# First group of x in two halves, matmuls on a zeroed tile ahead of it, and a reordered start and hand-over in a two-layer graph kernel

## Chip, cores and metric

The kernel runs on one core of a Trainium2 chip. The metric is the device time of one execution in microseconds (us); the kernel before took 991.57 us, the median of three runs (991.03 to 994.86).

## What is computed

N is 4096 nodes, D is 256 features. Layer 0 is attention masked by the adjacency matrix, layer 1 a normalised graph convolution; each is followed by a residual and a layer norm.

```python
def _L0_gnn_ref(x, adj, weight, bias, node_w, edge_w):
    node_att = softmax(x @ node_w, axis=0)
    h = x @ edge_w
    e = where(adj > 0, h @ h.T, NEG_BIG)
    edge_att = softmax(e, axis=1)
    return adj * (node_att * edge_att) @ (x @ weight) + bias

def _L1_gnn_ref(H, adj_matrix, W, b):
    A = adj_matrix + eye(n)
    d = sum(A, axis=0) ** -0.5
    return tanh((d[:, None] * A * d[None, :] @ H) @ W.T + b)

x = _layernorm(x + _L0_gnn_ref(x, adj, ...))
x = _layernorm(x + _L1_gnn_ref(x, adj, ...))
```

## The kernel before

Every float32 operand of a matmul is split into a high and a low float16 half; a product is three float16 matmuls (high by high, high by low, low by high) per 128 rows of the contraction.

**Start (up to about 60 us).** x is handled in NG = 8 groups of 512 rows, held in `x1`. `load_group(g)` (L249) loads a group. ScalarE's `high_x(g)` (L644) writes its high half, VectorE's `low_x(g)` (L892) the low half, and `transpose_group(g)` on SyncE's DMA queue (L253 high, L256 low) transposes both into `xT[g]`, a part of the tile `M`. `project_h(g)` (L395) makes h with 12 matmuls of 512 columns, `project_support(g)` (L413) makes x @ weight with 24 of 257. TensorE runs h(0), support(0), h(1), support(1) up to group 3, then h(4) to h(7), then the scores of row block 0 (L441), and only then support(4) to support(7). The results are split again by `high_h` (L649), `low_h` (L898), `high_support` (L656) and `low_support` (L907, L911). `high_x(g + 3)` stands behind `high_support(g)` on ScalarE, so the transposes of group 6 wait for TensorE's support(3). The groups share `xs` buffers, NX = 6 of them.

SyncE issues every DMA, in the order of its program: x(0), edge_w, w0, node_w, x(1), then transposes and loads in turn; the first half-row of the adjacency, `A[:, 0, :]` (L299), stands between the transposes of groups 6 and 7, the second (L301) behind those of group 7.

**Row blocks.** There are NB = 32 row blocks of 128 rows. For each, `scores(i)` (L441, 48 matmuls) writes four pieces of 1024 columns into three PSUM pairs `E[0..2]`, so the fourth piece waits until VectorE has read the first. `negate` (L670, ScalarE) turns the adjacency into a mask, `mask_and_max` (L943, VectorE) adds it to the scores and takes the maximum, `exps` (L694) and `high_part` (L704) on ScalarE and `low_part` (L955) on VectorE make the weights in halves, `transpose_piece` (L318) transposes them through the DMA queue into `PT`, and `product(i)` (L454, L456, 64 matmuls of 512 and of 256 columns) multiplies them with the support. `check` (L886, VectorE) tests the adjacency's values and releases `A` for the next load (L267). `to_bytes` (L678) packs two row blocks into `U`, which `store_pair` (L276) writes to a scratch tensor `adj8` in DRAM. scores(i + 1) stands ahead of product(i) on TensorE. Between row blocks 0 and 1, VectorE and ScalarE also have the splits of support(4) to support(7), whose PSUM pairs scores(1) needs: it waits on `sup_split` 15 and 16, which `low_support(7)` gives.

**Hand-over to layer 1 (about 710 to 740 us).** `load_transposed(k)` (L343) reads a pair of row blocks from `adj8` transposed into `AT[k]`, again in `M`. The first stands ahead of the last store, the second behind the four transposed pieces of row block 31. TensorE waits for both (L522, L523) before the first `aggregate_tile` (L499); from there its matmuls follow each other, with `linear` (L491) between.

```python
            for w in range(W):
                transpose_piece(NB - 1, 1, w)
            load_transposed(1, pair_rows(1))
...
            pe.wait_ge(at_loaded[0], 16)
            pe.wait_ge(at_loaded[1], 16)
```

## Time and profile before

| | |
|---|---|
| median of three runs | 991.57 us |
| the profiled execution, whole | 990.88 us |
| its span, first to last instruction | 989.1 us |
| TensorE busy (matmuls) | 957.7 us, 97% |
| VectorE busy | 744.4 us, 75% |
| ScalarE busy | 612.1 us, 62% |
| GpSimd busy | 184.1 us, 19% |
| mean granted TensorE clock | 0.992 |

The profile is of one execution. Busy times are modelled for TensorE, whose matmuls overlap, so 97% says that it seldom waits, not that it runs at its peak. A gap on an engine counts only if what released it lies on the chain that ends last. The whole time is 1.78 us above the span: what lies around the first and the last instruction.

### The profile page before, as it was taken

The numbers are of one execution on the slowest core, as the hardware profiler recorded it, in microseconds if no ns is written. First come the engines' busy times: TensorE is split into PE (matmuls) and PEld (weight loads), VectorE is DVE, ScalarE is ACT, GpSimd is POOL, SyncE is SP. The second block draws the span as 40 slices with busy tenths as digits, with TensorE's granted clock in tenths as the row PEclk, the third lists the DMA queues.
The fourth block names the chain that finished last, engine by engine and source line by source line (L and its number), as shares of the span: only waits on it lengthen the run. The fifth ranks groups of instructions, "written<-read, shape, count | busy, mean of one in ns | idle before, by whom it ended". The sixth has DMA issues, their size and how long they took to land.

```text
span 989.1 us, 17033 instructions
## 1 busy us (share of the span) xinstructions
PE 957.7 (97%) x5248; PEld 511.4 (52%) x5248; DVE 744.4 (75%) x1878; ACT 612.1 (62%) x762; POOL 184.1 (19%) x495
## 2 busy tenths in 40 slices
PE   5899999999999999999999999999989999999996
PEld 3454555555555555555555555555544444444574
DVE  4579898898988989888898888988892444454476
ACT  4477788888888888878788787887861000000010
POOL 1002132331313313143131431313220000000000
PEclk9899999999999999999999999999999999999998
DMA  9939999899989889898898988989892344324401
GB/s 234 237 96 232 201 243 230 241 232 204 243 217 250 224 203 244 218 255 218 204 243 211 256 227 200 243 201 262 187 189 42 89 101 102 78 58 93 101 23 35
DMA packets 372035, 182.13 MB, mean 184 GB/s; under 512 B 352544, under 2 KB 361760, under 8 KB 361760
## 3 DMA queue, kind: packets, MB, share of 16 engines
q1 hardware_dynamic: 372000, 181.70, 76.0%
q8 instruction: 18, 0.29, 0.1%
q14 instruction: 17, 0.14, 0.0%
HBM read 72.35 MB, written 20.97 MB: 94 GB/s over the span
## 4 chain that ended last, share of the span: by engine, by line
PE 84%; DVE 4%; DMA 1%; issue 1%; ACT 0%; SPq 0%; DVEq 0%
PE s_E L441 31%; PE s_O L454 20%; PE s_E L499 19%; PE s_O L456 10%; PE s_E L491 2%; PE s_E L540 2%; DMA s_M<-adj 1%; DVE s_M L955 1%; DVE s_junk L886 1%; DVE s_negs L973 0%; DVE s_nt L1015 0%; SPq L318 0%; DVE s_X L955 0%; DVE s_colsum L968 0%; DVE s_ny L1018 0%
## 5 line engine op out<-in xcount | busy, mean ns | idle before, releaser
L441 PE MATMUL s_E<-s_hT,s_hI 128*128 128x512 f16 x1536 | 339.0, 381 | 3.1 <-DVE s_logits L911 2.6
L454 PE MATMUL s_O<-s_sup,s_PT 128*128 128x512 f16 x1024 | 334.6, 379 | 0.6 <-DMA s_PT<-s_X 0.6
L456 PE MATMUL s_O<-s_sup,s_PT 128*128 128x256 f16 x1024 | 279.1, 273 | 0.0
L441 PEld LDWEIGHTS s_E<-s_hT,s_hI 128*128 128x128 f16 x1536 | 150.7, 98 | 183.2 <-issue 6.1
L499 PE MATMUL s_E<-s_M,s_hT 128*128 128x512 fp8e4 x896 | 197.5, 379 | 2.6 <-DMA s_M<-adj 2.6
L694 ACT ACTIVATE s_M<-s_M,s_negmax 128x1024 f32<-128x1024 f32 x128 | 145.5, 1137 | 53.9 <-DVE s_negmax L950 53.9
L454 PEld LDWEIGHTS s_O<-s_sup,s_PT 128*128 128x128 f16 x1024 | 100.2, 98 | 121.5 <-issue 0.9
L886 DVE SCALAR_TENSOR_TENSOR s_junk<-s_A 128x1024 f16<-128x1024 f32 x128 | 156.8, 1225 | 0.0
L943 DVE CUSTOM_DVE_ANT_0 s_M<-s_E,s_negs 128x1024 f32<-128x1024 f32 x128 | 156.3, 1222 | 0.3 <-issue 0.3
L704 ACT ACTIVATE s_M<-s_M 128x1024 f16<-128x1024 f32 x96 | 101.5, 1057 | 67.4 <-DVE s_M L955 60.0
L499 PEld LDWEIGHTS s_E<-s_M,s_hT 128*128 128x128 f16 x896 | 87.6, 98 | 103.4 <-issue 3.0
L955 DVE SCALAR_TENSOR_TENSOR s_M<-s_M 128x1024 f16<-128x1024 f32 x96 | 124.0, 1291 | 6.1 <-ACT s_M L704 1.1
L670 ACT ACTIVATE s_negs<-s_A 128x1024 bf16<-128x1024 f32 x128 | 127.2, 1041 | 0.4 <-DMA s_A<-in_adj_dram 0.4
L678 ACT ACTIVATE s_U<-s_A 128x2048 uint8<-128x2048 f32 x64 | 121.3, 1897 | 0.0
L818 ACT ACTIVATE s_A<-s_A 128x256 f32<-128x256 f32 x32 | 13.3, 417 | 160.3 <-DVE s_A L1194 160.3
L456 PEld LDWEIGHTS s_O<-s_sup,s_PT 128*128 128x128 f16 x1024 | 100.2, 98 | 14.9
L592 POOL TENSOR_TENSOR s_nt<-s_ny 128x1 f32<-128x1 f32 x96 | 19.3, 201 | 442.6 <-DVE s_ny L999 437.6
L955 DVE SCALAR_TENSOR_TENSOR s_X<-s_M,s_X 128x1024 f16<-128x1024 f32 x32 | 39.2, 1225 | 60.9 <-ACT s_X L704 60.9
L1194 DVE SCALAR_TENSOR_TENSOR s_A<-s_E,s_dunscaled,s_b_sb 128x256 f32<-128x256 f32 x32 | 15.4, 483 | 91.0 <-PE s_E L491 90.6
L596 POOL TENSOR_TENSOR s_nt<-s_nt,s_consts 128x1 f32<-128x1 f32 x96 | 48.4, 504 | 7.7 <-POOL s_nt L594 0.3
L395 PE MATMUL s_E<-s_M,s_X 128*128 128x512 f16 x96 | 25.9, 429 | 14.8 <-DMA s_M<-s_PT 14.8
L581 POOL TENSOR_TENSOR s_x<-s_x,s_b_sb 128x256 f32 (+1 forms) x32 | 39.1, 1223 | 0.1
(129 smaller groups left out, 710.1 us busy)
## 6 DMA issues: line engine op xcount, KB each, us to landing
s_A<-in_adj_dram SPq DMA_DIRECT2D x64, 1024.0 KB, 5.1
adj<-s_U SPq DMA_DIRECT2D x16, 1024.0 KB, 5.0
s_x<-in_x_dram SPq DMA_DIRECT2D x8, 512.0 KB, 4.8
out_dram<-s_A SPq DMA_DIRECT2D x32, 128.0 KB, 1.7
s_PT<-s_M SPq DMA_TRANSPOSE x96, 4.5
s_PT<-s_X SPq DMA_TRANSPOSE x32, 4.4
s_PT<-in_L_gnn_edge_w_dram SPq DMA_DIRECT2D x1, 256.0 KB, 3.8
s_PT<-in_L_gnn_weight_dram SPq DMA_DIRECT2D x1, 256.0 KB, 4.1
```

Source lines behind the costliest of these rows:

```text
L441: last = nc.tensor.matmul(E[w % NE][:, half * CH:(half + 1) * CH], hI[:, b, s, k, :], hT[:, m, k, col:col + CH], start=(n == 0), stop=(n = ...
L454: nc.tensor.matmul(O[b][:, :], PT[:, w, t * P:(t + 1) * P], sup[:, j, :], start=(j == 0), stop=False)
L456: last = nc.tensor.matmul(O[b][:, 0:D], PT[:, w, PC + t * P:PC + (t + 1) * P], sup[:, j, 0:D], start=False, stop=(j == NB - 1))
L499: last = nc.tensor.matmul(HB[b][k], G[:, jj, s * D + k * P:s * D + (k + 1) * P], AT8[:, 2 * b:2 * b + 2, jj * 2 * P:(jj + 1) * 2 * P], sta ...
L596: nc.gpsimd.tensor_tensor(t, t, consts15[:, 0:1], ALU.add).then_inc(newton, 1)
L670: nc.scalar.activation(negs[:, w, :], A[:, w // HW, (w % HW) * PC:(w % HW + 1) * PC], ACT.Copy, bias=NEG_BIG, scale=-NEG_BIG).then_inc(neg ...
L678: nc.scalar.activation(U_lanes[:, h * HALF:(h + 1) * HALF, b], A[:, h, :], ACT.Copy, scale=BYTE_ONE).then_inc(u_ready, 1)
L694: nc.scalar.activation(M[:, b, w * PC:(w + 1) * PC], M[:, b, w * PC:(w + 1) * PC], ACT.Exp, bias=negmax[:, b:b + 1], scale=1.0, accum_out= ...
L704: nc.scalar.activation(HL[b][w][:, 0:PC], M[:, b, w * PC:(w + 1) * PC], ACT.Copy, scale=P_SCALE).then_inc(p_high, 1)
L886: nc.vector.scalar_tensor_tensor(out=junk[:, w % 2, :], in0=a, scalar=1.0, in1=a, op0=ALU.is_equal, op1=ALU.not_equal, accum_out=unequal[: ...
L943: nc.vector.tensor_tensor_reduce(out=M[:, b, w * PC:(w + 1) * PC], in0=E[w % NE], in1=negs[:, w, :], scale=1.0, scalar=-3.0e38, op0=ALU.ad ...
L955: nc.vector.scalar_tensor_tensor(out=HL[b][w][:, PC:2 * PC], in0=M[:, b, w * PC:(w + 1) * PC], scalar=P_SCALE, in1=HL[b][w][:, 0:PC], op0= ...
```

## The change

Seven edits.

1. x(0) is loaded in two halves of two rows of blocks each (semaphores `x_half`, `x_loaded[0]`), with node_w between them; w0 comes before edge_w. High half, low half and transposes of group 0 are done per half (`transpose_first`), so `x_high` and `x_split` count one more from there on.
2. TensorE runs WARM = 16 matmuls of 512 columns on a zeroed tile (`junk`) into `E[1]`, released by a VectorE memset. Then come the first half of support(0), h(0), the second half of support(0), and the groups as before. w0 is split ahead of edge_w.
3. Both loads of the first adjacency row block stand behind the transposes of group 7; the loads of the biases stand behind the transposes of w1.
4. ScalarE: `high_h(7)` stands ahead of `negate(0, 0)`.
5. ScalarE: `high_support(6)` and `high_support(7)` stand one `exps` and one `high_part` earlier.
6. VectorE: `check(1, 0)` and `check(1, 1)` stand behind `low_support(7)` and two `low_part`s.
7. Hand-over: AT[1] is loaded in two halves. The first stands ahead of the transposed pieces of row block 31, the second behind them; TensorE waits for the second only at jj = 16 of 32.

```diff
+            def transpose_first(half):
+                signal = xt_half if half == 0 else xt_loaded[0]
+                done, cols = half + 1, slice(half * CH, (half + 1) * CH)
+                sp.wait_ge(x_high, done)
+                sp.dma_start_transpose(xT[0][:, 0, 2 * half:2 * half + 2, :, :].rearrange("p r k n -> p (r k) n"),
+                                       xs[0][:, 0, cols]).then_inc(signal, 16)
+                sp.wait_ge(x_split, done)
...
-            load_group(0)
-            sp.dma_start(edge_sb, edge_w.rearrange("(k p) d -> p k d", p=P)).then_inc(w_loaded, 16)
...
+            for r in range(0, GR, 2):
+                sp.dma_start(x1[:, r:r + 2, :], x_rows[:, r:r + 2, :]).then_inc(x_loaded[0] if r else x_half, 16)
+                if r == 0:
+                    sp.dma_start(w0n[:, :, D:D + 1], node_w.rearrange("(k p) d -> p k d", p=P),
+                                 allow_slow_non_contiguous=True).then_inc(w0_loaded, 16)
+            sp.dma_start(w0n[:, :, 0:D], w0.rearrange("(k p) d -> p k d", p=P)).then_inc(w0_loaded, 16)
+            sp.dma_start(edge_sb, edge_w.rearrange("(k p) d -> p k d", p=P)).then_inc(edge_loaded, 16)
             load_group(1)
-            transpose_group(0)
+            for half in range(2):
+                transpose_first(half)
...
             transpose_group(6)
-            sp.dma_start(A[:, 0, :], adj_halves[0, 0]).then_inc(a_loaded[0], 16)
             transpose_group(7)
-            sp.dma_start(A[:, 1, :], adj_halves[0, 1]).then_inc(a_loaded[1], 16)
...
+            for h in range(2):
+                sp.dma_start(A[:, h, :], adj_halves[0, h]).then_inc(a_loaded[h], 16)
...
             store_pair(NB - 1, pair_rows(NB // 2 - 1))
+            load_transposed_half(1, 0, at_half)
             for w in range(W):
                 transpose_piece(NB - 1, 1, w)
-            load_transposed(1, pair_rows(1))
+            load_transposed_half(1, 1, at_loaded[1])
...
+            pe.wait_ge(warm_ready, 1)
+            for _ in range(WARM):
+                nc.tensor.matmul(E[1][:, 0:CH], junk[:, 0, 0:P], junk[:, 0, 0:CH], start=True, stop=True)
+            pe.wait_ge(w_split, 1)
+            pe.wait_ge(xt_half, 32)
+            project_support(0, range(1))
             pe.wait_ge(w_split, 2)
-            for g in range(NG // 2):
+            project_h(0)
+            project_support(0, range(1, 2))
+            for g in range(1, NG // 2):
...
             pe.wait_ge(at_loaded[0], 16)
-            pe.wait_ge(at_loaded[1], 16)
+            pe.wait_ge(at_half, 16)
             for jj in range(NB):
+                if jj == NB // 2:
+                    pe.wait_ge(at_loaded[1], 16)
                 pe.wait_ge(g_split, jj + 1)
...
             high_h(6)
+            high_h(7)
             for g in range(2, 6):
                 act.wait_ge(xt_loaded[g], 32)
             act.wait_ge(a_loaded[0], 16)
             negate(0, 0, first=True)
-            high_h(7)
...
             high_support(5)
+            high_support(6)
             exps(0, 0, 2)
-            high_support(6)
+            high_support(7)
             high_part(0, 0, 1)
             exps(0, 0, 3)
-            high_support(7)
             high_part(0, 0, 2)
...
+            nc.vector.memset(junk[:, 0, 0:CH], 0.0).then_inc(warm_ready, 1)
...
             low_support(6)
-            check(1, 0)
             low_support(7)
             low_part(0, 0, 1)
+            check(1, 0)
+            low_part(0, 0, 2)
             check(1, 1)
-            low_part(0, 0, 2)
             low_part(0, 0, 3)
```

## Rows read from the trace of the kernel before

**Rows 1.** The page: the chain that ended last, shares of the span by engine.

```profile
PE 84%; DVE 4%; DMA 1%; issue 1%; ACT 0%; SPq 0%; DVEq 0%
```

**Rows 2.** Waits of TensorE: who waited for whom, us in total, times, longest.

```profile
PE s_E L395 <- DMA s_M<-s_PT: 14.8, 3, 10.7
PE s_E L499 <- DMA s_M<-adj: 2.6, 1, 2.6
PE s_E L441 <- DVE s_logits L911: 2.6, 1, 2.6
...
PE s_E L441 <- DVE s_piecemax L943: 0.5, 1, 0.5
```

**Rows 3.** Timeline from the start: start us, us, engine, line, operation [idle before <-releaser].

```profile
4.24 1.06 ACT L644 ACTIVATE s_PT<-s_x 128x1024 f16<-128x1024 f32 x1 [2.23 <-DMA s_x<-in_x_dram]
...
10.67 4.23 PE L395 MATMUL s_E<-s_M,s_X 128*128 128x512 f16 x12 [10.67 <-DMA s_M<-s_PT]
...
17.40 2.75 PE L395 MATMUL s_E<-s_M,s_X 128*128 128x512 f16 x12
```

**Rows 4.** Line L256 alone, its second transpose, issued at 11.8 us: time from issue to landing.

```profile
DMA to landing us min/median/max: 5.1/5.1/5.1
```

**Rows 5.** Timeline from 33 to 54 us.

```profile
34.92 1.23 SPq L253 DMA_TRANSPOSE s_M<-s_PT  x1
...
37.59 0.58 SPq L299 DMA_DIRECT2D s_A<-in_adj_dram  x1
...
39.38 2.76 PE L395 MATMUL s_E<-s_M,s_X 128*128 128x512 f16 x12 [0.88 <-DMA s_M<-s_PT]
39.49 3.88 SPq L256 DMA_TRANSPOSE s_M<-s_PT  x1
...
43.65 1.06 ACT L670 ACTIVATE s_negs<-s_A 128x1024 bf16<-128x1024 f32 x1 [0.45 <-DMA s_A<-in_adj_dram]
...
45.42 5.30 PE L395 MATMUL s_E<-s_M,s_X 128*128 128x512 f16 x12 [3.27 <-DMA s_M<-s_PT]
...
53.84 1.23 DVE L943 CUSTOM_DVE_ANT_0 s_M<-s_E,s_negs 128x1024 f32<-128x1024 f32 x1
```

**Rows 6.** Stretches: us, busy of PE PEld DVE ACT POOL, granted clock, DMA share, GB/s.

```profile
35.00:36.00 1.00, 1.00 (x7) 0.43 (x5) 1.00 (x1) 1.00 (x2) 0.00 (x0) 1.00 0.02 3
...
42.00:43.00 1.00, 0.15 (x1) 0.00 (x0) 0.00 (x0) 0.82 (x1) 0.00 (x0) 1.00 0.96 329
46.00:50.00 4.00, 4.00 (x11) 1.36 (x9) 0.00 (x0) 0.00 (x0) 0.00 (x0) 0.50 1.08 317
```

**Rows 7.** Timeline from 68 to 106 us.

```profile
75.11 12.21 PE L441 MATMUL s_E<-s_hT,s_hI 128*128 128x512 f16 x48 [2.57 <-DVE s_logits L911]
...
106.01 2.76 PE L441 MATMUL s_E<-s_hT,s_hI 128*128 128x512 f16 x12 [0.52 <-DVE s_piecemax L943]
```

**Rows 8.** The same on VectorE, 72 to 83 us.

```profile
72.73 1.21 DVE L886 SCALAR_TENSOR_TENSOR s_junk<-s_A 128x1024 f16<-128x1024 f32 x1
...
81.39 0.18 DVE L1079 TENSOR_REDUCE s_small<-s_logits 128x1 f32<-128x32 f32 x1
...
82.36 1.22 DVE L943 CUSTOM_DVE_ANT_0 s_M<-s_E,s_negs 128x1024 f32<-128x1024 f32 x1
```

**Rows 9.** VectorE in one stretch: us, busy (x), granted clock, DMA share, GB/s.

```profile
82.30:106.00 23.70, 23.43 (x43) 1.00 1.00 239
```

**Rows 10.** Timeline of the hand-over, SyncE's DMA queue, then TensorE.

```profile
717.19 1.85 SPq L318 DMA_TRANSPOSE s_PT<-s_X  x1
...
721.79 0.38 PE L454 MATMUL s_O<-s_sup,s_PT 128*128 128x512 f16 x1 [0.58 <-DMA s_PT<-s_X]
...
735.79 33.83 PE L499 MATMUL s_E<-s_M,s_hT 128*128 128x512 fp8e4 x156 [2.65 <-DMA s_M<-adj]
```

**Rows 11.** Landing of the last piece (L318, issued 724.2) and of AT[1] (L343, issued 726.9).

```profile
DMA to landing us min/median/max: 5.6/5.6/5.6
...
DMA to landing us min/median/max: 8.6/8.6/8.6
```

More of the change, by code:

```diff
@@ L147, in split_path @@
               for g in range(NG)]
+        WARM = 16
         NE = 3
@@ L163, in split_path @@
         LIN = [E[2][:, b * CH:b * CH + D] for b in range(2)]
-        w_loaded = sem("w_loaded")
+        w0_loaded = sem("w0_loaded")
+        edge_loaded = sem("edge_loaded")
+        w1_loaded = sem("w1_loaded")
         b_loaded = [sem(f"b_loaded{i}") for i in range(2)]
         x_loaded = [sem(f"x_loaded{g}") for g in range(NG)]
+        x_half = sem("x_half")
+        xt_half = sem("xt_half")
+        warm_ready = sem("warm_ready")
         xt_loaded = [sem(f"xt_loaded{g}") for g in range(NG)]
@@ L171, in split_path @@
         a_loaded = [sem(f"a_loaded{i}") for i in range(2)]
+        at_half = sem("at_half")
         u_stored = sem("u_stored")
@@ L249, in load_group @@
                 sp.dma_start(x1[:, g * GR:(g + 1) * GR, :], x_groups[g]).then_inc(x_loaded[g], 16)
+            def transpose_first(half):
[5 more added lines that the diff above has]
+                sp.wait_ge(x_split, done)
+                sp.dma_start_transpose(xT[0][:, 1, 2 * half:2 * half + 2, :, :].rearrange("p r k n -> p (r k) n"),
+                                       xs[0][:, 1, cols]).then_inc(signal, 16)
             def transpose_group(g):
-                sp.wait_ge(x_high, g + 1)
+                sp.wait_ge(x_high, g + 2)
                 sp.dma_start_transpose(xT[g][:, 0, :, :, :].rearrange("p r k n -> p (r k) n"), xs[g % NX][:, 0, :]
                                        ).then_inc(xt_loaded[g], 16)
-                sp.wait_ge(x_split, g + 1)
+                sp.wait_ge(x_split, g + 2)
                 sp.dma_start_transpose(xT[g][:, 1, :, :, :].rearrange("p r k n -> p (r k) n"), xs[g % NX][:, 1, :]
@@ L308, in _ @@
                                        ).then_inc(wt_loaded, 16)
+            for b, (dest, source) in enumerate(((b0_sb, b0), (b1_sb, b1))):
+                sp.dma_start(dest[:, :], bass.AP(source.tensor, source.offset, [[0, P], [1, D]])
+                             ).then_inc(b_loaded[b], 16)
             for h in range(2):
@@ L344, in load_transposed, with load_transposed_half @@
                                        ).then_inc(at_loaded[k], 16)
+            def load_transposed_half(k, h, signal):
+                sp.dma_start_transpose(AT[:, k, h * HALF:(h + 1) * HALF].rearrange("p (t r) -> p t r", r=P),
+                                       adj8[k * P:(k + 1) * P, h * HALF:(h + 1) * HALF]).then_inc(signal, 16)
             for w in range(W):
@@ L397, in project_h, with project_support @@
                 last.then_inc(h_ready, 1)
-            def project_support(g):
-                for half in range(2):
+            def project_support(g, halves=range(2)):
+                for half in halves:
                     m = 2 * g + half
@@ L616, in _ @@
             pool.wait_ge(b_loaded[1], 16)
[L617 removed]
+            pool.wait_ge(x_split, NG + 1)
             add_bias(0)
@@ L641, in high_x @@
                 act.wait_ge(x_loaded[g], 16)
+                if g == NX:
+                    act.wait_ge(xt_half, 32)
                 if g >= NX:
@@ L726, in high_g @@
                                          ).then_inc(g_high, 1)
-            high_x(0)
-            act.wait_ge(w_loaded, 48)
+            for half in range(2):
+                act.wait_ge(x_loaded[0] if half else x_half, 16)
+                nc.scalar.activation(xs[0][:, 0, half * CH:(half + 1) * CH],
+                                     x1[:, 2 * half:2 * half + 2, :].rearrange("p r d -> p (r d)"),
+                                     ACT.Copy, scale=X_SCALE).then_inc(x_high, 1)
+            act.wait_ge(w0_loaded, 32)
+            nc.scalar.activation(w0n16[:, 0, :, :], w0n, ACT.Copy, scale=W0_SCALE).then_inc(w_high, 1)
+            act.wait_ge(edge_loaded, 16)
             nc.scalar.activation(edge16[:, 0, :, :], edge_sb, ACT.Copy, scale=EDGE_SCALE).then_inc(w_high, 1)
-            nc.scalar.activation(w0n16[:, 0, :, :], w0n, ACT.Copy, scale=W0_SCALE).then_inc(w_high, 1)
             high_x(1)
@@ L912, in low_support @@
                                             1.0 / (X_SCALE * W0_SCALE), None, ALU.mult).then_inc(sup_split, 1)
-            low_x(0)
-            for n, (halves, whole, scale) in enumerate(((edge16, edge_sb, EDGE_SCALE), (w0n16, w0n, W0_SCALE))):
+            nc.vector.memset(junk[:, 0, 0:CH], 0.0).then_inc(warm_ready, 1)
+            for half in range(2):
+                cols = slice(half * CH, (half + 1) * CH)
+                dve.wait_ge(x_high, half + 1)
+                nc.vector.scalar_tensor_tensor(
+                    out=xs[0][:, 1, cols], in0=x1[:, 2 * half:2 * half + 2, :].rearrange("p r d -> p (r d)"),
+                    scalar=X_SCALE, in1=xs[0][:, 0, cols], op0=ALU.mult, op1=ALU.subtract).then_inc(x_split, 1)
+            for n, (halves, whole, scale) in enumerate(((w0n16, w0n, W0_SCALE), (edge16, edge_sb, EDGE_SCALE))):
                 dve.wait_ge(w_high, n + 1)
```

13 lines of the change are left out of this document (3 added, 10 removed).

## The prediction

> **What bounds the kernel now.** I read the chain that ended last first: TensorE holds 84% of it [rows 1]. So what matters is when TensorE stands still or runs slowly, and its list of waits is the second view. It is short [rows 2]: 14.8 us for transposes of x at the start, 2.6 us for AT[1] at the hand-over, 2.6 us for `low_support` between row blocks 0 and 1, 0.5 us for a mask. The row blocks of layer 0 and the groups of layer 1 hold no other waits worth naming and the change doesn't touch them, so three places are to be worked out.
>
> *Start.* The first real matmul comes at 10.67 us, and 12 matmuls take 4.23 us where the same 12 later take 2.75 [rows 3]: 0.43 us each for the first ones against 0.22, TensorE's clock at 1.2 against 2.4 GHz. From h(1) on TensorE runs without a break until h(6) waits 0.88 and h(7) 3.27 us for their transposes, and h(7), after that pause, is slow again, 5.30 us [rows 5], at a granted clock of 0.50 [rows 6]. Behind it come the scores, and the first mask starts at 53.84 [rows 5].
>
> *Between row blocks 0 and 1.* TensorE stands for 2.57 us until 75.11 and then needs 12.21 us for 48 matmuls [rows 7], slow at first. But it isn't the last there: VectorE is busy 23.43 of the 23.70 us from 82.3 to 106.0 [rows 9], and TensorE waits for its mask at 106.01 [rows 7]. So what counts up to 106 us is the start of VectorE's unbroken stretch, the mask at 82.36 [rows 8].
>
> *Hand-over.* TensorE waits 0.58 us for the first transposed piece of row block 31, and 2.65 us for AT[1] [rows 10].
>
> **The change part by part.**
>
> *Earlier start, halves and zero matmuls (edits 1 and 2).* Group 1's low half is issued at 11.79 and lands 5.1 us later [rows 4], at 16.9, and h(1) starts at 17.40 [rows 3]. With the change h(0) and support(0) can be done by about 14.5: they start when group 0 has landed, at about 10.6 as before, since the queue is full of the same bytes ahead of it, and need 2.6 us for h(0) at the fast clock and 1.3 for the half of support(0) that is left. Then TensorE waits for group 1, which stands behind the same loads. The gain is thus not the 1.5 us of the clock (4.23 less 2.75) and the halves together, but what h(1) has of slack, 17.40 less 16.9 = 0.5 us. Even without the zero matmuls h(0) would end in time, so I cost them at nothing: 16 by 0.43 = 6.9 us from about 1.2 us on end by 8.1, and group 0's first half can't be there before. What covers them is the wait of 10.7 us; if it were gone they would cost what of them lies beyond. The bounds of this part are 0 (group 3 or another lands just in time and takes it back) and 1.2 us (the queue's pause below). I take 0.5. It counts only because group 6's transposes stand behind ScalarE's work on support(3): they are issued at 34.92, and the DMA engines are all but idle just after (share 0.02) [rows 5, 6].
>
> *Adjacency load behind group 7 (edit 3).* It is issued at 37.59 with group 7's transposes behind it [rows 5]. It moves 1.05 MB, which at the 329 GB/s of its stretch [rows 6] is 3.2 us. Group 7 now lands at 45.4 - 3.2 - 0.5 = 41.7, h(6) ends at about 41.3, so there is no pause and h(7) runs fast. The first mask needs h(7), then 12 matmuls of the scores, then 0.2 us. Before: 53.84 - 45.42 = 8.4 us. Now 2.6 + 2.6 + 0.2 = 5.4 us. The mask starts at 41.7 + 5.4 = 47.1, which is 6.7 us earlier.
> Who waits for what was moved: the mask needs `negate(0, 0)`, and that needs the adjacency. It is issued some 2 us before group 7 has landed and its data follow it directly, 41.7 + 3.2 = 44.9, up to 1 us later with the landing's own delay; ScalarE does `high_h(7)` first (edit 4), until about 45.7, and negates by 46.9. That is 0.2 us ahead of the scores, a thin cover: each us beyond is paid in full. `high_h(7)` no longer stands behind an adjacency that is late, or the second piece of the scores would pay. The biases are read much later and cost nothing.
>
> *Splits of the support ahead of checks (edits 5 and 6).* Two checks of 1.21 us, from 72.73 on [rows 8], stand between the splits and the weights on VectorE, while ScalarE waits for VectorE and the other way round. I replayed both engines with the durations of the trace: `high_support(7)` can end at 72.9 (TensorE is done with its last pair at 75.11 - 2.57 = 72.5 [rows 7]), `low_support(7)` at 74.1, `low_part(1)` at 75.25, `low_part(3)` at 79.85. The reduction that begins at 81.39 then begins 1.5 us earlier, and the mask of 82.36 with it [rows 8]. TensorE's pause shrinks from 2.57 to about 1.1 us and its clock may stay up, but it will have to wait for VectorE at the fourth piece of scores(1) and of scores(2), so nothing beyond the 1.5 comes of that. Bounds: 0 (the saved time is spent at another hand-over of the two engines) and 2.4 (one check per start and end). I take 1.5.
>
> *Hand-over (edit 7).* TensorE no longer waits 2.65 us, but half of AT[1] now stands ahead of the transposed pieces. AT[1] lands at 726.9 + 8.6 = 735.5, the last piece at 724.2 + 5.6 = 729.8 [rows 11], so the queue spends 5.7 us on it and 2.85 on a half. The first piece, issued at 717.19, is on TensorE at 721.79 [rows 10], 4.6 us that show a queue still busy with the last store; so most of the 2.85 is added, I take 2.4, and the piece is there at 724.2. The others follow at the queue's pace and aren't the last. Product(31) ends 2.4 us later, at 735.5, and layer 1 starts then. Against 735.79 that is 0.2 to 0.3 us; I take 0.2. Bounds: the whole 2.65 as a gain, if the half slips into pauses of the queue, and a loss of 2.5, if the half takes more than that or the clock falls.
>
> The sum: 6.7 + 1.5 + 0.2 = 8.4 us. From the profiled execution, 990.88 - 8.4 = 982.5. That execution is 0.7 us below the median of the runs, so I predict **983.2 us**.
>
> **A rule that speaks against it.** The first load of x, 512 KB, was issued at 0.73 us and ScalarE had it at 4.24 [rows 3]. "DMA: Bandwidth & Descriptors" of the Trainium skill, section "Rules for kernel authors", advises to coalesce many small transfers into one large, and its section on the anatomy of one DMA gives a fixed cost of about 2.0 us for each. By that the four transfers that the change adds would cost 8 us if each paid it in line, an estimate by that page. The trace agrees with the size for one transfer (1.9 us, worked out below), not with its being paid in line (below too).
>
> **The rivals.**
>
> *The clock falls in a new pause.* TensorE now pauses 2.4 us between 14.5 and 16.9 and some 3.0 us (0.58 + 2.4) ahead of product(31). Rows speak both ways: after 3.27 us it was slow [rows 5], after 2.57 too [rows 7], after 2.65 it was not [rows 10], 156 matmuls in 33.83 us, 0.217 each. The price at product(31) is that of h(7), 5.30 less 2.76 = 2.5 us. 983.2 + 2.5 = 985.7. At h(1) the same 2.5 less the 0.5 of slack would reach group 6 and cost about 2 as well.
>
> *The adjacency becomes the wait.* If SyncE is held at group 7's last transpose as now (until 39.49 + 3.88 = 43.4 [rows 5]) and the load needs some 5.9 us after that, it lands at 49.3 and the mask starts at 50.4, 3.4 us earlier instead of 6.7. 983.2 + 3.3 = 986.5. Against it: what held SyncE there was the adjacency itself in the queue.
>
> *The hand-over gains in full.* The half finds room in the queue: 983.2 - 2.5 = 980.7.
>
> *The gain is given back.* TensorE starts its row blocks earlier, but VectorE has no room until 106 us [rows 9], and were it full beyond that, TensorE would wait again in each block. At most the 8.2 us of the first three parts could go so, which would be 991.4, and this is also the rival that the edits don't do what they say. Against it: TensorE shows no wait for a mask after 106 us.
>
> *Each added transfer pays its fixed part in line* (the other side). A fixed part shows in the first load: 3.5 us from issue to use, of which 512 KB at 329 GB/s are 1.6, so 1.9 us fixed [rows 3, 6]. If the queue were held by it, the three added ahead of group 7 cost 5.7 us; the one at the hand-over costs 1.9, makes TensorE's pause there 4.9 us and brings the slow clock's 2.5. Then 983.2 + 5.7 + 1.9 + 2.5 = 993.3, slower by 0.2%. It decides from about 1.5 us for each transfer on. Against it: AT[1] landed 5.7 us after the last piece though it was issued when that was under way [rows 11], and 1.05 MB in 5.7 us leaves no room for much beside data. With a fixed part twice as long, the same mechanism gives 983.2 + 11.4 + 3.8 + 2.5 = 1000.9.
>
> **How the numbers follow.** What this kernel's measurement can tell from no change is about 0.5%, 5 us: faster means below 986.6. I give the forecast 0.46 (its own range, from the bounds above taken together, 981.3 to 985.2), the fallen clock 0.22, the late adjacency 0.08, the full hand-over 0.11, the gain given back in part or whole 0.09, the fixed parts 0.04 (half of it beyond 996.5). The forecast, the clock and the full hand-over are faster, and half of the late adjacency: 0.83. Slower by over 0.5%: 0.02. Left for within 0.5%: 0.15. The range reaches from 980.3 to 987.2: it takes in all but the given back gain, the fixed parts and the ends of the others, 0.8.
>
> **What would show it.** In the new profile: h(1) within 0.6 us of group 1's landing near 16.5 to 16.9, with a pause before it; matmuls of h(0) at 0.22 us each; no pause over 1 us between h(6) and h(7), and h(7) in 2.8 us; the first mask near 47.1; the last low half of row block 0 and the mask of row block 1 some 8.2 us ahead of before, at about 74.2; the fourth piece of scores(2) still waiting for a mask; and at the hand-over a wait ahead of product(31) of about 3 us in place of the one ahead of layer 1, layer 1 starting 8.4 us earlier, near 727.4. The prediction is wrong if the adjacency lands behind 46 us, if VectorE's stretch still begins where it did relative to the first mask, or if product(31) is slow.

## The result, and the profile after

The changed kernel took 985.22 us, the median of four runs (985.16 to 986.17); the kernel before took 991.30 beside it. The ratio is 0.9931, with a 95% interval of 0.9911 to 0.9951: 6.1 us less where 8.1 were predicted. The profiled execution took 985.16 us with a span of 983.3, against 989.1. The stretches below are read from that execution: 5.8 us of its span went, 8.4 were forecast.

TensorE's waits, who waited for whom, us in total, times, longest, of the changed kernel, answer to [rows 2]:

```profile
PE s_O L438 <- DMA s_M<-s_PT: 3.6, 1, 3.6
PE s_O L487 <- DMA s_PT<-s_X: 2.9, 1, 2.9
PE s_E L474 <- DVE s_piecemax L991: 2.1, 2, 1.3
...
PE s_E L474 <- DVE s_logits L953: 1.1, 1, 1.1
PE s_E L420 <- DMA s_M<-s_PT: 0.9, 2, 0.5
```

The wait for AT[1] is gone; in its place stands one of 2.9 us for the first transposed piece of row block 31. The waits for transposes of x are short now, but there are more of them. The timeline, start us, us, engine, line, operation [idle before <-releaser], answers to [rows 3] up to 30 us and to [rows 5] behind:

```profile
1.19 5.00 PE L444 MATMUL s_E<-s_junk 128*128 128x512 f16 x16 [1.19 <-DVE s_junk L956]
...
8.17 1.26 SPq L265 DMA_TRANSPOSE s_M<-s_PT  x1
...
9.48 1.13 SPq L256 DMA_DIRECT2D s_x<-in_x_dram  x2
...
9.80 1.80 PE L438 MATMUL s_O<-s_PT,s_M 128*128 128x257 f16 x12 [3.61 <-DMA s_M<-s_PT]
...
11.40 4.16 PE L420 MATMUL s_E<-s_M,s_X 128*128 128x512 f16 x12
...
11.94 3.43 SPq L273 DMA_TRANSPOSE s_M<-s_PT  x1
...
17.42 2.76 PE L420 MATMUL s_E<-s_M,s_X 128*128 128x512 f16 x12 [0.53 <-DMA s_M<-s_PT]
...
28.35 2.76 PE L420 MATMUL s_E<-s_M,s_X 128*128 128x512 f16 x12 [0.25 <-DMA s_M<-s_negs]
...
36.84 2.76 PE L420 MATMUL s_E<-s_M,s_X 128*128 128x512 f16 x12 [0.48 <-DMA s_M<-s_U]
...
40.01 5.39 PE L420 MATMUL s_E<-s_M,s_X 128*128 128x512 f16 x24 [0.41 <-DMA s_M<-s_PT]
...
45.24 10.52 PE L474 MATMUL s_E<-s_hT,s_hI 128*128 128x512 f16 x48
...
46.63 2.00 ACT L707 ACTIVATE s_negs<-s_A 128x1024 bf16<-128x1024 f32 x2 [0.17 <-DMA s_A<-in_adj_dram]
...
48.19 1.23 DVE L991 CUSTOM_DVE_ANT_0 s_M<-s_E,s_negs 128x1024 f32<-128x1024 f32 x1
```

The 16 zero matmuls end at 6.19; after 3.61 us of pause h(0) is slow again, 4.16 us. h(1) starts at 17.42, as before. h(6) and h(7) are one stretch of 24 matmuls at the fast clock, 5.39 us, where they took 2.76 and 5.30 with 3.27 us between them. The first mask starts at 48.19, 5.65 us earlier. Row block 1, answering to [rows 7] and [rows 8]:

```profile
67.99 7.93 PE L474 MATMUL s_E<-s_hT,s_hI 128*128 128x512 f16 x36 [1.10 <-DVE s_logits L953]
...
74.35 0.18 DVE L1127 TENSOR_REDUCE s_small<-s_logits 128x1 f32<-128x32 f32 x1
...
98.90 2.76 PE L474 MATMUL s_E<-s_hT,s_hI 128*128 128x512 f16 x12 [1.28 <-DVE s_piecemax L991]
```

The fourth piece of scores(2) starts 7.11 us earlier, still on VectorE's word. And the hand-over, answering to [rows 10], with two of the pairs of matmuls behind the pause:

```profile
707.42 4.81 SPq L367 DMA_TRANSPOSE s_M<-adj  x1
712.42 1.99 SPq L338 DMA_TRANSPOSE s_PT<-s_X  x1
...
717.03 0.38 PE L487 MATMUL s_O<-s_sup,s_PT 128*128 128x512 f16 x1 [2.93 <-DMA s_PT<-s_X]
...
718.59 0.63 PE L487 MATMUL s_O<-s_sup,s_PT 128*128 128x512 f16 x1
719.02 0.42 PE L489 MATMUL s_O<-s_sup,s_PT 128*128 128x256 f16 x1
...
729.91 10.31 PE L532 MATMUL s_E<-s_M,s_hT 128*128 128x512 fp8e4 x47
```

A pair takes 0.64 us (718.59 to 719.23) where it takes 0.33 at the fast clock. Two stretches of that row block (us, busy of PE PEld DVE ACT POOL, granted clock, DMA share, GB/s):

```profile
717.00:718.00 1.00, 0.97 (x5) 0.53 (x6) 1.00 (x1) 0.00 (x0) 0.00 (x0) 0.69 1.17 217
...
720.00:721.00 1.00, 1.00 (x6) 0.44 (x5) 0.63 (x5) 0.00 (x0) 0.58 (x3) 0.60 1.09 196
```

The clock fell within the first of them, after TensorE had started again at 717.03, and was up again before the end of the second; between them it was 0.50. From the first matmul of product(31) to layer 1 it is 12.9 us; before, 721.79 to 733.14 were 11.35. Layer 1 starts only 5.88 us earlier: 1.2 of the 7.11 us are given back.

### The profile page after: what moved, and what is told of

It is laid out like the page before. It is cut to its first block, busy times and chain, and to the rows that moved or that the text cites. A ratio compares the mean times of both kernels' runs of the same rounds, so it can differ in the third digit from the quotient of the medians.

```text
span 983.3 us, 17074 instructions
## 1 busy us (share of the span) xinstructions
PE 960.4 (98%) x5264; PEld 512.5 (52%) x5264; DVE 744.6 (76%) x1880; ACT 612.3 (62%) x763; POOL 184.4 (19%) x495
## 4 chain that ended last, share of the span: by engine, by line
PE 86%; DVE 3%; DMA 1%; issue 1%; ACT 0%; DVEq 0%; SPq 0%
PE s_E L474 31%; PE s_O L487 21%; PE s_E L532 19%; PE s_O L489 11%; PE s_E L524 2%; PE s_E L575 2%; DMA s_PT<-s_X 0%; DVE s_M L1003 0%; DMA s_PT<-s_M 0%; DVE s_nt L1063 0%; DVE s_X L1003 0%; DVE s_junk L928 0%; DVE s_colsum L1016 0%; DVE s_ny L1066 0%; DVE s_y L1252 0%
## 5 line engine op out<-in xcount | busy, mean ns | idle before, releaser
L1016 DVE TENSOR_TENSOR s_colsum<-s_colsum,s_U 128x4096 uint16<-128x4096 uint16 x16 | 36.7, 2293 | 1.4
```

## The experiments

All twelve in one table: where the profiled execution of each kernel had h(1) and the first mask started, the fourth piece of scores(2), TensorE's pause ahead of product(31), the start of layer 1 and the pause ahead of it, and the span. The last columns are the median of the timed runs and the ratio to the kernel before, with its interval. Each ratio is to the kernel before as timed beside that kernel: its median was 991.30 for the row "changed", 992.75 for undo7 to e3456, 992.08 for only34 to only12 and 992.43 for the last four. So medians compare only within such a group, and ratios between groups.

| kernel | h(1) | mask | scores(2) | pause | layer 1 | pause | span | median | ratio |
|---|---|---|---|---|---|---|---|---|---|
| before | 17.40 | 53.84 | 106.01 | 0.58 | 735.79 | 2.65 | 989.1 | 991.30 | 1 |
| changed | 17.42 | 48.19 | 98.90 | 2.93 | 729.91 | 0 | 983.3 | 985.22 | 0.9931 [0.9911, 0.9951] |
| undo7 | 17.43 | 48.16 | 98.98 | 0.78 | 728.72 | 2.08 | 983.6 | 983.65 | 0.9909 [0.9893, 0.9926] |
| fill7 | 17.15 | 47.67 | 98.47 | 0.65 | 728.34 | 0 | 981.5 | 983.84 | 0.9923 [0.9907, 0.9938] |
| warm32 | 17.44 | 49.13 | 99.91 | 3.71 | 731.70 | 0 | 985.0 | 986.81 | 0.9947 [0.9931, 0.9962] |
| e3456 | 17.82 | 48.14 | 98.91 | 0.55 | 728.72 | 2.70 | 983.4 | 985.28 | 0.9925 [0.9908, 0.9942] |
| only34 | 18.77 | 49.13 | 101.29 | 0.75 | 731.43 | 2.82 | 984.6 | 987.25 | 0.9954 [0.9939, 0.9969] |
| only56 | 18.39 | 53.58 | 104.34 | 0.68 | 735.11 | 3.53 | 990.4 | 990.18 | 0.9983 [0.9970, 0.9997] |
| only7 | 19.00 | 54.28 | 106.44 | 3.38 | 736.22 | 0 | 989.5 | 991.40 | 0.9996 [0.9984, 1.0008] |
| only12 | 18.37 | 55.53 | 107.70 | 0.77 | 737.31 | 1.94 | 990.7 | 991.91 | 0.9995 [0.9983, 1.0008] |
| after_again | 17.66 | 47.99 | 98.68 | 3.00 | 729.71 | 0 | 983.1 | 984.75 | 0.9929 [0.9917, 0.9941] |
| warm0 | 18.28 | 48.65 | 99.42 | 0.64 | 729.21 | 2.59 | 984.5 | 986.73 | 0.9947 [0.9934, 0.9960] |
| whole_t | 18.02 | 48.51 | 99.22 | 0.64 | 727.91 | 1.25 | 981.4 | 984.27 | 0.9924 [0.9911, 0.9938] |
| fill_l1 | 17.49 | 47.97 | 98.74 | 0.62 | 728.16 | 0.19 | 981.8 | 984.53 | 0.9926 [0.9913, 0.9939] |

Single runs of the kernel before lie between 990.1 and 994.9 us, 4.8 us apart, in 50 runs; the four of the first group alone are 4.0 us apart.

**undo7: edit 7 undone.**

```diff
-            load_transposed_half(1, 0, at_half)
             for w in range(W):
                 transpose_piece(NB - 1, 1, w)
-            load_transposed_half(1, 1, at_loaded[1])
+            load_transposed(1, pair_rows(1))
...
-            pe.wait_ge(at_half, 16)
+            pe.wait_ge(at_loaded[1], 16)
             for jj in range(NB):
-                if jj == NB // 2:
-                    pe.wait_ge(at_loaded[1], 16)
```

> The changed kernel with edit 7 alone undone: AT[1] is one load again, behind the four transposed pieces of row block 31, and TensorE waits for all of it. Theory (the half of AT[1] ahead of the pieces costs more than it gives, because TensorE's pause ahead of product(31) grows from 0.6 to 2.9 us and lets its clock fall): the pause is 0.6 us again, the matmuls of product(31) take 0.38 and 0.27 us from the first on, layer 1 starts about 1.3 us earlier than in the changed kernel (near 728.6 us), and the time is about 983.9 us. Rival (edit 7 gives the 2.65 us of the wait for AT[1] and the loss lies elsewhere): the time is 986 us or more.

The pause ahead of product(31) is 0.78 us again and layer 1 starts at 728.72, 1.2 us earlier, as expected. The profiled execution ends no earlier for it, though: 983.6 against 983.3. The row shows why, and the stretches behind it (us, busy of PE PEld DVE ACT POOL, granted clock, DMA share, GB/s):

```profile
728.72 5.52 PE L530 MATMUL s_E<-s_M,s_hT 128*128 128x512 fp8e4 x17 [2.08 <-DMA s_M<-adj]
```

```profile
730.00:732.00 2.00, 2.00 (x6) 0.73 (x5) 2.00 (x6) 2.00 (x6) 1.61 (x6) 0.50 1.28 291
732.00:734.00 2.00, 2.00 (x8) 0.78 (x7) 2.00 (x6) 2.00 (x6) 1.61 (x6) 0.77 0.71 130
```

Here the clock fell at the other pause, ahead of layer 1: 17 matmuls in 5.52 us, 0.32 each. This execution, 985.40 us, is also the slowest of the kernel's four; the others took 982.48 to 983.68. The ratio is 0.2% below the changed kernel's, but the intervals of the two overlap.

**fill7: 11 matmuls that nobody reads ahead of product(31).**

```diff
             product(NB - 2, 0)
+            pe.wait_ge(e_masked, W * (NB - 1) + 2)
+            pe.wait_ge(a_checked, W * NB)
+            for _ in range(11):
+                nc.tensor.matmul(E[1][:, 0:CH], junk[:, 0, 0:P], junk[:, 0, 0:CH], start=True, stop=True)
             product(NB - 1, 1, with_degrees=True)
```

> The changed kernel with 11 matmuls of 512 columns on the spare tile ahead of product(31), whose results are not read: TensorE works through its pause of 2.9 us there instead of standing still. Theory (the clock falls because TensorE stands still): the pause shrinks to about 0.6 us, product(31) runs at 0.33 us for each pair of matmuls from its start, and the time is about 1.6 us lower than the changed kernel's, 983.6 us. Rival (the pairs are slow for another reason, such as the reads of PT against the DMA engines' writes): they stay slow and the time stays at 985.2 us.

```profile
713.51 2.54 PE L520 MATMUL s_E<-s_junk 128*128 128x512 f16 x11
716.70 0.38 PE L487 MATMUL s_O<-s_sup,s_PT 128*128 128x512 f16 x1 [0.65 <-DMA s_PT<-s_X]
...
717.02 0.38 PE L487 MATMUL s_O<-s_sup,s_PT 128*128 128x512 f16 x1
```

```profile
717.00:718.00 1.00, 1.00 (x9) 0.60 (x8) 1.00 (x2) 0.00 (x0) 0.00 (x0) 1.00 1.15 201
```

With the data as late as in the changed kernel, product(31) runs at the fast clock from its first pair on: 716.70 to 728.34 are 11.6 us, 1.2 less than in the changed kernel. The DMA engines were as busy as there (share 1.15 against 1.17), and the granted clock is 1.00 where it was 0.69: the slow pairs were slow by the clock, and the rival falls. That filling the pause is what kept the clock up is one execution against three of four without it, since only7 below kept the clock after a pause of 3.38 us. From the fourth piece of scores(2) to the end this kernel needs 883.0 us, the changed one 884.4.

**warm32: 32 zero matmuls.**

```diff
-        WARM = 16
+        WARM = 32
```

> The changed kernel with 32 instead of 16 matmuls on the zeroed tile, so that TensorE works until about 9.6 us, when the first half of group 0 lands. Theory (h(1) waits for group 1's transposes, so what comes ahead of it is hidden): support(0) and h(0) now run at the fast clock, h(0) in about 2.75 us where it took 4.16, TensorE's wait ahead of h(1) grows from 0.5 to about 2 us, and the time stays at 985.2 us within 0.3. Rival (the fast clock at the start is worth its 1.4 us): 983.8 us.

```profile
1.19 9.38 PE L444 MATMUL s_E<-s_junk 128*128 128x512 f16 x32 [1.19 <-DVE s_junk L956]
...
11.73 2.75 PE L420 MATMUL s_E<-s_M,s_X 128*128 128x512 f16 x12
17.44 2.76 PE L420 MATMUL s_E<-s_M,s_X 128*128 128x512 f16 x12 [1.63 <-DMA s_M<-s_PT]
23.81 2.76 PE L420 MATMUL s_E<-s_M,s_X 128*128 128x512 f16 x12 [0.95 <-DMA s_M<-s_negs]
```

h(0) takes 2.75 us, 1.4 less, and h(1) starts at 17.44 all the same behind a longer wait: what is gained ahead of h(1) is hidden by group 1's landing. The rest missed: group 2 landed over a microsecond later than in the changed kernel, h(2) waited 0.95 us, and the ratio was 0.9947 against 0.9931, with intervals that overlap. Why group 2 is late here stays open.

**e3456: the kernel before with edits 3 to 6 alone.** Its diff is those of only34 and only56, below, together.

> The kernel before with edits 3 to 6 alone: adjacency loads behind the transposes of group 7, high_h(7) ahead of negate(0, 0), splits of the support ahead of the checks. No halves of x, no zero matmuls, no divided AT[1]. Theory (edits 1 and 2 gain nothing and delay the transposes by about 0.5 us, edit 7 costs 1.3 us): h(7) runs fast, the first mask starts at about 47.6 us, the time is about 983.4 us, the lowest of the four. Rival (the early start is worth something downstream): no lower than the kernel with edit 7 alone undone, or higher by up to 1 us.

The first mask starts at 48.14, as in the changed kernel, and the span is the same within 0.1 us. That much fits the theory that edits 1, 2 and 7 together give nothing. But it isn't the lowest of the four, and the mask came 0.5 us later than expected: 985.28 against 983.65 for the kernel that has edits 1 and 2 as well, with runs from 983.36 to 986.14 against 982.48 to 985.40. The runs overlap, and the rival (the early start is worth something) is not excluded. warm0 below separates the zero matmuls from the halves.

**only34: edits 3 and 4 alone.**

```diff
             transpose_group(6)
-            sp.dma_start(A[:, 0, :], adj_halves[0, 0]).then_inc(a_loaded[0], 16)
             transpose_group(7)
-            sp.dma_start(A[:, 1, :], adj_halves[0, 1]).then_inc(a_loaded[1], 16)
+            for h in range(2):
+                sp.dma_start(A[:, h, :], adj_halves[0, h]).then_inc(a_loaded[h], 16)
...
             high_h(6)
+            high_h(7)
...
             negate(0, 0, first=True)
-            high_h(7)
```

The loads of the biases stand behind the transposes of w1, as in edit 3.

> The kernel before with edits 3 and 4 alone: both adjacency loads behind the transposes of group 7, high_h(7) ahead of negate(0, 0). Theory (this is where nearly all of the gain lies): group 7 lands near 42.6 us instead of 45.4, h(7) follows h(6) without a pause and takes 2.75 us instead of 5.30, the first mask starts at about 48.2 us instead of 53.84, and TensorE still pauses 2.6 us ahead of scores(1). Time 5.6 us below before, 985.7 us if before is 991.3; 1.5 us more in executions in which the clock falls at the hand-over. Rival (without the splits moved, VectorE gives the gain back): less than 4 us.

```profile
18.77 2.75 PE L395 MATMUL s_E<-s_M,s_X 128*128 128x512 f16 x12
...
40.86 5.47 PE L395 MATMUL s_E<-s_M,s_X 128*128 128x512 f16 x24 [0.99 <-DMA s_M<-s_PT]
```

The pause ahead of h(7) is gone and its clock is up. By the ratio the time fell by 4.6 us, with an interval of 3.1 to 6.1, where 5.6 were expected; the profiled execution had h(1) only at 18.77. From h(1) to the first mask it took 30.36 us. Over all kernels with these edits that stretch is 30.3 to 30.8 us (warm32: 31.7), over the four without 35.2 to 37.2. The difference of the means, warm32 left out, is 5.5 us. Part of it varies: from h(7) to the mask, before and only12 needed 8.4 us, only56 and only7 7.2, as the clock came up sooner after the pause. Which of edits 3 and 4 gives how much is not shown, since neither ran without the other. The rival of less than 4 us lies within the interval of the time, but not its reason: VectorE's stretch from the mask to scores(2), 52.16 us, is as long as before.

**only56: edits 5 and 6 alone.**

```diff
             high_support(5)
-            exps(0, 0, 2)
             high_support(6)
+            exps(0, 0, 2)
+            high_support(7)
             high_part(0, 0, 1)
             exps(0, 0, 3)
-            high_support(7)
...
             low_support(6)
-            check(1, 0)
             low_support(7)
             low_part(0, 0, 1)
-            check(1, 1)
+            check(1, 0)
             low_part(0, 0, 2)
+            check(1, 1)
```

> The kernel before with edits 5 and 6 alone: the splits of support(6) and support(7) ahead of the checks and one exps and high_part. Theory: the reduction over the logits starts 1.4 us earlier, near 80.0 us, TensorE's pause ahead of scores(1) shrinks from 2.6 to 1.1 us, and since VectorE works without a pause up to the fourth piece of scores(2), the time falls by just 1.4 us, to 989.9 if before is 991.3. Rival (the pause of TensorE and its slow clock after it are what counts): 3 us or more.

```profile
73.38 3.40 PE L441 MATMUL s_E<-s_hT,s_hI 128*128 128x512 f16 x15 [1.10 <-DVE s_logits L911]
```

The same place in only7, which has neither of the two edits:

```profile
75.54 7.93 PE L447 MATMUL s_E<-s_hT,s_hI 128*128 128x512 f16 x36 [2.57 <-DVE s_logits L919]
```

The pause is 1.10 us as expected, and from the first mask to the fourth piece of scores(2) it took 50.76 us. This is the steadiest number of the study: 52.16 or 52.17 in the four kernels without these edits, 50.69 to 50.82 in the ten with them. So they are worth 1.4 us; the time fell by 1.7, with an interval of 0.3 to 3.0. The rival's 3 us stands only at the interval's end, and only7 speaks against its reason: there TensorE paused 2.57 us ahead of scores(1) as before but its clock stayed up, 36 matmuls in 7.93 us, and the stretch took 52.16 us all the same. TensorE's slow clock behind that pause is not what counts.

**only7: edit 7 alone.**

```diff
+            load_transposed_half(1, 0, at_half)
             for w in range(W):
                 transpose_piece(NB - 1, 1, w)
-            load_transposed(1, pair_rows(1))
+            load_transposed_half(1, 1, at_loaded[1])
...
-            pe.wait_ge(at_loaded[1], 16)
+            pe.wait_ge(at_half, 16)
             for jj in range(NB):
+                if jj == NB // 2:
+                    pe.wait_ge(at_loaded[1], 16)
```

> The kernel before with edit 7 alone: AT[1] in two halves, the first ahead of the transposed pieces of row block 31. Theory (the half delays those pieces): TensorE's pause ahead of product(31) grows from 0.6 to 2.9 us, the clock falls and costs 1.6 us there, the wait for AT[1] is gone, and layer 1 starts 1.3 us later than before, near 737.1 us; the time is 0 to 1.3 us above before (nothing or less where the clock falls before too). Rival (what made the pause in the changed kernel was its being earlier): a gain of 2.6 us.

```profile
725.02 0.38 PE L460 MATMUL s_O<-s_sup,s_PT 128*128 128x512 f16 x1 [3.38 <-DMA s_PT<-s_X]
725.24 0.27 PE L462 MATMUL s_O<-s_sup,s_PT 128*128 128x256 f16 x1
725.35 0.38 PE L460 MATMUL s_O<-s_sup,s_PT 128*128 128x512 f16 x1
```

The pause grew to 3.38 us and the wait for AT[1] went, but the clock stayed up here, against the theory; layer 1 took over at 736.22 and not near 737.1. The time is that of before, 0.9996: the rival of a gain of 2.6 us falls.

**only12: edits 1 and 2 alone.**

```diff
-            load_group(0)
+            for r in range(0, GR, 2):
+                sp.dma_start(x1[:, r:r + 2, :], x_rows[:, r:r + 2, :]).then_inc(x_loaded[0] if r else x_half, 16)
...
-            transpose_group(0)
+            for half in range(2):
+                transpose_first(half)
...
+            pe.wait_ge(warm_ready, 1)
+            for _ in range(WARM):
+                nc.tensor.matmul(E[1][:, 0:CH], junk[:, 0, 0:P], junk[:, 0, 0:CH], start=True, stop=True)
```

> The kernel before with edits 1 and 2 alone: x(0) loaded, split and transposed in two halves, 16 matmuls on a zeroed tile ahead of them. Theory (h(1) waits for group 1's transposes, and each transpose costs SyncE about 1.3 us to issue whether it is whole or half, so that four in place of two put group 1 behind by some 0.5 us): h(1) starts at 17.4 us as before, h(3) some 0.4 us later than 27.9, the time is within 0.6 us of before. Rival (the earlier start and the faster clock carry through): 1.5 to 3 us lower.

```profile
11.28 2.08 PE L436 MATMUL s_O<-s_PT,s_M 128*128 128x257 f16 x12 [4.51 <-DMA s_M<-s_PT]
13.16 3.88 PE L418 MATMUL s_E<-s_M,s_X 128*128 128x512 f16 x12
18.37 2.76 PE L418 MATMUL s_E<-s_M,s_X 128*128 128x512 f16 x12
...
47.09 5.30 PE L418 MATMUL s_E<-s_M,s_X 128*128 128x512 f16 x12 [3.20 <-DMA s_M<-s_PT]
```

h(1) did not start at 17.4 here: the first half of group 0 landed at 11.28 in place of 9.80. The time is that of before within the interval. By themselves the two edits give nothing that the times show. It is not the pause ahead of h(7) that hides a gain: it was 3.27, 3.19, 3.23 and 3.20 us in the four kernels that have it, whether h(6) came at 39.38 or at 41.13, so h(7) follows h(6). Here nothing was gained ahead of it, and h(3) waited 0.51 us for group 3.

**after_again: the changed kernel once more.**

> The changed kernel once more, for a second profile and a time on the same chip as the kernels beside it. Theory (what edit 7 costs is a pause of TensorE long enough for its clock to fall in nearly every execution): TensorE again pauses about 2.9 us ahead of product(31), its first pairs of matmuls take 0.64 us in place of 0.33, and the time is about 1.5 us above that of the kernel without edit 7. Rival (edit 7 neither costs nor gives): the same time as without it, within 0.5 us.

The pause is 3.00 us and the clock fell again: 716.88 to 729.71 are 12.8 us. The ratio is 0.9929 against undo7's 0.9909, with intervals that overlap; whole_t and fill_l1 below, timed beside it and without edit 7, are 0.5 and 0.2 us faster, which is nearer to the rival. Whether edit 7 costs anything in the time stays open; it does not give anything.

**warm0: the halves of x without zero matmuls** (and without edit 7).

```diff
-            pe.wait_ge(warm_ready, 1)
-            for _ in range(WARM):
-                nc.tensor.matmul(E[1][:, 0:CH], junk[:, 0, 0:P], junk[:, 0, 0:CH], start=True, stop=True)
```

> The changed kernel without edit 7 and without the 16 matmuls on the zeroed tile; the halves of x stay. In the profiles so far h(0) took 4.2 to 5.3 us without zero matmuls and 2.8 to 4.2 with them. Theory (h(1) waits for group 1's transposes, landed at about 17.4 us, and support(0) and h(0) at the slow clock end by about 16.5): h(1) starts at 17.4 us all the same, or up to 0.5 us later, and the time is that of the kernel with the 16 matmuls within 0.5 us. Rival (the zero matmuls carry through): 1 us or more slower.

```profile
10.40 2.74 PE L436 MATMUL s_O<-s_PT,s_M 128*128 128x257 f16 x12 [10.40 <-DMA s_M<-s_PT]
12.94 4.18 PE L418 MATMUL s_E<-s_M,s_X 128*128 128x512 f16 x12
18.28 2.75 PE L418 MATMUL s_E<-s_M,s_X 128*128 128x512 f16 x12
```

The theory missed and the rival holds. All of support(0)'s first half and most of h(0) are slow, so that h(1) starts at 18.28, without a wait: TensorE itself is late, not group 1. The ratio's interval, 0.9934 to 0.9960, lies above that of the same kernel with 16 zero matmuls (undo7), 0.9893 to 0.9926, and the median is 2.0 to 2.5 us above those of the three kernels timed beside it that have them. The profile accounts for 0.5 us at the first mask; where the rest comes from stays open.

**whole_t: x(0) loaded and split in halves, transposed whole** (without edit 7).

```diff
-            for half in range(2):
-                transpose_first(half)
+            for s, ready in ((0, x_high), (1, x_split)):
+                sp.wait_ge(ready, 2)
+                sp.dma_start_transpose(xT[0][:, s, :, :, :].rearrange("p r k n -> p (r k) n"), xs[0][:, s, :]
+                                       ).then_inc(xt_loaded[0], 16)
```

> The changed kernel without edit 7, with x(0) loaded and split in halves but transposed whole: two transposes of 128x1024 for group 0 in place of four of 128x512. Theory (a transpose costs SyncE 1.3 us to issue, whole or half, and the two that are added put the loads of groups 2 and 3 and the transposes of group 1 behind): these loads are issued at about 8 us in place of 9.48, group 1 lands at about 16.8 in place of 17.4, TensorE waits less ahead of h(1), and the first mask starts up to 0.5 us earlier. Rival (the DMA engines, not SyncE's issuing, set group 1's landing): group 1 lands at 17.4 us again and the time doesn't move.

```profile
5.89 2.69 SPq L304 DMA_TRANSPOSE s_M<-s_PT  x2
8.62 1.41 SPq L255 DMA_DIRECT2D s_x<-in_x_dram  x2
...
11.78 2.99 SPq L272 DMA_TRANSPOSE s_M<-s_PT  x1
```

Two whole transposes take SyncE 2.69 us; the four halves took 5.2, 1.26 to 1.31 each. The loads behind them are issued 0.9 us earlier, and group 1's low half lands 5.1 us after 11.78, at 16.9, in place of 17.3 (11.94 + 5.4) in the changed kernel. The other kernels agree: group 1's low half landed at 16.2 to 16.9 us in the six that transpose group 0 whole, at 17.1 to 18.3 in the eight with halves. So the two added transposes do put group 1 behind. That they do it by SyncE's time to issue them fits the loads' 0.9 us, but the low half itself was issued only 0.16 us earlier, so it is argued and not shown. It buys nothing: group 0, now whole, comes at 11.10, h(1) at 18.02, and the first mask isn't earlier.

**fill_l1: 9 matmuls that nobody reads ahead of layer 1** (without edit 7).

```diff
+            for _ in range(9):
+                nc.tensor.matmul(E[1][:, 0:CH], junk[:, 0, 0:P], junk[:, 0, 0:CH], start=True, stop=True)
             pe.wait_ge(w1_scaled, 1)
             pe.wait_ge(at_loaded[0], 16)
```

> The changed kernel without edit 7 and with 9 matmuls of 512 columns on the spare tile ahead of TensorE's wait for AT[1]; their results are not read. Theory (in the kernel without edit 7 the clock fell in the pause of 2.1 us ahead of layer 1 in the profiled execution, and layer 1 took 254.9 us from its first matmul to the end where it took 253.3 before): TensorE works through most of the pause, layer 1 takes 253.3 us in every execution, and the time is the lowest of all, about 983.3 us with a spread smaller than without the filling. Rival (the 254.9 us have another cause): they come back.

```profile
725.87 2.11 PE L553 MATMUL s_E<-s_junk 128*128 128x512 f16 x9
728.16 1.02 PE L530 MATMUL s_E<-s_M,s_hT 128*128 128x512 fp8e4 x4 [0.19 <-DMA s_M<-adj]
```

Layer 1 takes 253.6 us from its first matmul to the end (981.8 less 728.16), where undo7 took 254.9, so the clock stayed up here. It also stayed up in four of the eight profiles that have this pause unfilled (253.2 to 253.5 us in before, only34, only12 and whole_t, 254.7 to 255.3 in undo7, e3456, only56 and warm0), so one execution does not show that the filling did it. The time doesn't follow: 984.53 is not the lowest, and runs from 983.61 to 985.88 are hardly narrower than undo7's 982.48 to 985.40.

## Why the prediction was right, and where it was not

It was right in sign, the time lies within the range of 980.3 to 987.2 us, and the largest gain lay where it said. But it lies at the upper end of the range that the forecast gave for itself, 981.3 to 985.2, and two of the three things that the text named as signs of being wrong came about: product(31) was slow, and the adjacency landed behind 46 us. In span, 2.6 us of the 8.4 were missing: 1.1 at the mask, 1.4 at the hand-over, 0.1 elsewhere.

*Adjacency load behind group 7.* The mechanism held in each part: no pause ahead of h(7), fast clock, the mask set by the scores with ScalarE's `negate` just ahead (its data came 0.17 us after ScalarE was free). From h(7) to the mask 5.5 us (42.7 to 48.19) were needed, 5.4 predicted. The size was off: the mask came 5.65 us earlier, not 6.7. Group 7 landed at 42.6 (39.43 + 3.2), not at 41.7, as h(6) ended, which had itself started late (next step); by the text's own rows h(6) would have ended at 41.5 (39.38 less 0.5, plus 2.6), not 41.3. The adjacency landed at 46.6 and not by 45.9; that cost 0.17 us on ScalarE and nothing at the mask, since the scores were late as well. So the cover held by luck: the first negation ended at about 47.6, and a mask at 47.1 would have waited for it.

*The slack of h(1) as a gain of 0.5.* This step failed. The four halves held SyncE for 5.2 us, which the text did not count: it let the added transposes cost nothing at SyncE's queue. Group 1 landed at 17.3 in place of 16.9, and whole_t took that back. Then TensorE waited for group 3, which the text had only as its lower bound: h(3) started at 28.35 in place of 27.90. Group 6's transposes follow support(3), so h(6) came at 40.01 in place of 39.38, 0.6 us later and not 0.5 earlier. That is the missing microsecond of the mask. Over all profiles it is less plain: h(1) to h(6) took 22.0 to 22.1 us in the five kernels with the old start and 22.2 to 23.3 in the seven with halves and zero matmuls, but h(1) came at 17.40 to 19.00 in the former and at 17.15 to 18.37 in the latter. Most of what h(1) gains there is lost again up to h(6).

*Zero matmuls at nothing.* The text was right that they cost nothing by their own length: they ended at 6.19 us. It was right that a fast h(0) is hidden (warm32), and wrong that without them h(0) would end in time: in warm0 it did not. It also expected 2.6 us for h(0), which took 4.16, since the zero matmuls ended 3.6 us before the data came. Behind this is a reading of one execution as if it were all: h(1) at 17.40 in the profile of before is the earliest of five with that start, the others have 17.82 to 19.00, because TensorE itself was late. The slack of 0.5 us against group 1's landing was that one execution's.

*Splits ahead of checks.* 1.5 us predicted, 1.4 measured, for the reason given: the pause of TensorE shrank by 1.5 us and its clock stayed up, and what counted was when VectorE's unbroken stretch begins.

*Hand-over.* The pause was predicted at 3.0 us and was 2.93. The step that failed was that TensorE's clock would stay up in it. It fell in three of the four profiles with that pause, at 1.5 us each (12.88 less 11.35), less than the 2.5 that the rival had as its price. The 2.5 were read from h(7), where the clock was down from 44.5 to 51.2 us; at product(31) it was down only from 717.4 to 720.8. So the hand-over gave back 1.2 us where 0.2 were to be gained. The rival of the fallen clock, 985.7, came nearest to the measured 985.22, and its mechanism occurred; that its number is so near is luck, since its price was 1 us too high and the mask's missing microsecond made up for it. Nor does edit 7 alone decide whether the clock falls: without it, it fell at the pause ahead of layer 1 in half of the profiles.

*The other rivals.* The adjacency did not become the wait. The gain was not given back to VectorE's masks: from the fourth piece of scores(2) to the end the kernels need 882.2 to 886.1 us, and the changed kernel's 884.4 against 883.1 before are the hand-over. And fixed parts are not paid in line at the 1.9 us that the rival took from the first load: the changed kernel has four transfers more and got faster, where that rival had 993.3. The 2.0 us that the prediction gives beside it stand in a section on transfers that GpSimd issues, "Anatomy of one DMA — SWDGE (gpsimd) path" of the Trainium skill's "DMA: Bandwidth & Descriptors"; all of these are SyncE's. What a transpose more does take is 1.3 us of SyncE. The advice to coalesce, in the section "Rules for kernel authors" of the Trainium skill's "DMA: Bandwidth & Descriptors", fits whole_t in direction: two transposes in place of four brought group 1 forward by 0.4 us, though not the mask.

## What to carry over

Order transfers by who needs them first: a load of 1 MB that nobody waits for yet, moved behind the transposes that TensorE waits for, gave 5.5 us together with the reordering on ScalarE that goes with it. A transpose split in two cost its issue time twice here, so splitting pays only if the queue that issues it has room. And before an effect of a microsecond is read from one profile, ask how far the same stretch varies between executions; here a segment between two events gave 1.4 us cleanly where the whole time gave 0.3 to 3.0.

## What the runs showed of the hardware

After a pause of TensorE the clock was sometimes down and sometimes not, and the length of the pause did not tell which. At the hand-over it was still fast after 1.25, 1.94, 2.65, 2.82 and 3.38 us, and slow after 2.08, 2.59, 2.70, 2.93, 3.00, 3.53 and 3.71 us. With the pause filled by matmuls it stayed up both times (0.65 and 0.19 us left). Nor does the clock always fall within the pause: in the changed kernel it fell at 717.4 us with TensorE at work again since 717.03, in undo7 at about 729.5 with TensorE at work since 728.72, but in before at 44.5, within the pause ahead of h(7).

The same 16 zero matmuls, from 1.19 us on, took 5.00, 5.50, 5.58, 5.94, 6.40, 6.42 and 6.54 us in seven profiles, so the clock rises at a different point of each execution. The landing of group 0 differs too: 10.32 to 11.05 us in the five kernels with the old start, 9.80 to 11.28 in the kernels with halves. How much of the unchanged kernel's spread comes from either is not shown. The row of the granted clock does not show this slow start: in before it reads 1.00 while six matmuls take 2.33 us, so there the durations decide.

```profile
10.67:13.00 2.33, 2.33 (x6) 0.87 (x7) 0.00 (x0) 0.00 (x0) 2.26 (x3) 1.00 1.04 332
```

SyncE needs as long to issue a transpose of 128x512 as one of 128x1024 where nothing holds it up: 1.25 to 1.33 us against 1.23 to 1.35.
